# A gated attention block on eight cores: value matmuls a group later, and the last two groups' tail put in another order

### What does this kernel compute?

```python
# 16 batches, 256 queries, 256 keys, model width 256, 16 heads of 16
def xattn(q_tokens, kv_tokens, mask):                       # full softmax attention
    scores = einsum('bhqd,bhkd->bhqk', q, k) / sqrt(16)
    scores = where(mask == 0, -1e9, scores)
    out = einsum('bhqk,bhkd->bhqd', softmax(scores), v)
    return out @ Wo.T + bo
def ffn(lhs, rhs):                                          # int8 product
    lhs_scale = max(amax(abs(lhs), rows), 1e-12) / 127      # one per row
    rhs_scale = max(amax(abs(rhs), columns), 1e-12) / 127
    acc = round(lhs / lhs_scale) @ round(rhs / rhs_scale)
    return acc * lhs_scale * rhs_scale
x = x + tanh(g_xattn) * xattn(layernorm(x), ctx, mask)
x = x + tanh(g_ffn) * ffn(layernorm(x), rhs)
```

### What does the change do?

The values of groups 1 to 5 are asked for four slots later (group 0 stays at slot 12), and ScalarE copies the strips correspondingly later. Groups 6 and 7 become one part for transposing and normalising, and group 7's value matmuls stand ahead of batch 0's projection, whose second half follows the transposes of the last part. The residual of batch 1 is copied into the PSUM bank by VectorE, in place of two matmuls with the identity; GpSimd prepares it ahead of the output weight. ScalarE, in place of VectorE, rounds batch 0 and copies the second half of the last transposed attention; its sums of squares of batch 0 come behind that.

```diff
-VALUES_AFTER = 10
-LATE_VALUES = (0,)
+VALUES_AFTER = 14
+EARLY_VALUES = (0,)
...
-        strip_bank = [s1[0], s1[1], s1[0], mix, s1[2]]
+        strip_bank = [s1[0], s1[1], s1[0], s1[2]]
...
-            return G * g + VALUES_AFTER + (2 if g in LATE_VALUES else 0)
+            return G * g + VALUES_AFTER - (2 if g in EARLY_VALUES else 0)
-        PARTS = ((0, 0, (0, 1)), (0, 1, (2, 3)), (1, 0, (0, 1)), (1, 1, (2,)), (1, 1, (3,)))
+        PARTS = ((0, 0, (0, 1)), (0, 1, (2, 3)), (1, 0, (0, 1)), (1, 1, (2, 3)))
...
GpSimd
             prepare_x(0)
+            prepare_x(1)
             pool.wait_ge(sm["wo_summed"], 1)
...
-            prepare_x(1)
...
ScalarE
                 act.wait_ge(sm["last_transposed"], 1)
                 act.activation(attn_t[1][:, 1, 0:P], last_bank[0][:, 0:P], ACT.Identity,
                                bias=param[:, 7:8]).then_inc(sm["last_ready_a"], 1)
+                act.wait_ge(sm["last_transposed"], 2)
+                act.activation(attn_t[1][:, 1, P:2 * P], last_bank[1][:, 0:P], ACT.Identity,
+                               bias=param[:, 7:8]).then_inc(sm["last_ready_b"], 1)
+
+            def round_first_rows():
+                act.wait_ge(sm["magic_ready"], 1)
+                act.wait_ge(sm["steps_ready"], 1)
+                for t in range(T):
+                    act.activation(y_round[0][:, t], centred0[:, t], ACT.Identity, bias=magic[:, 0:1],
+                                   scale=to_steps[0][:, t:t + 1]).then_inc(sm["rounded"], 1)
...
-                    if n == max_slot(g + 2):
+                    if n == (max_slot(g + 3) if g not in EARLY_VALUES else values_slot(g) + 1):
                         evacuate_strip(g)
...
             evacuate_strip(6)
             evacuate_attn(0, 0)
             evacuate_attn(0, 1)
-            sum_squares(0)
             evacuate_strip(7)
             evacuate_attn(1, 0)
             evacuate_last()
+            sum_squares(0)
+            round_first_rows()
             sum_squares(1)
             evacuate_first_y()
...
VectorE
+            def place_last_residual():
+                dve.wait_ge(sm["probs_ready"], HEADS)
+                dve.wait_ge(sm["xc_ready"], (T + 1) * B)
+                for t in range(T):
+                    dve.tensor_copy(o_bank[B - 1][t].rearrange("p t s -> p (t s)")[:, 0:D + 1],
+                                    xc[B - 1][:, t]).then_inc(sm["residual_placed"], 1)
...
             normalise(1)
+            place_last_residual()
             normalise(2)
+            normalise(3)
             centre()
-            normalise(3)
             find_amax(0)
-            normalise(4)
             find_step(0)
-            evacuate_last()
-            round_rows(0)
             find_amax(1)
             find_step(1)
             round_rows(1)
...
TensorE
-            def start_last_residual():
-                pe.wait_ge(sm["probs_ready"], HEADS)
-                pe.wait_ge(sm["xc_ready"], (T + 1) * B)
-                for t in range(T):
-                    pe.matmul(with_mean(B - 1, t), ident[:], xc[B - 1][:, t], start=True, stop=False)
...
                 values(6)
                 transpose_attn(0, 0)
                 transpose_attn(0, 1)
+                values(GROUPS - 1)
                 transpose_strips(2)
                 project_out(0, 0)
+                transpose_strips(3)
+                transpose_attn(1, 0)
                 project_out(0, 1)
-                transpose_strips(3)
-                values(GROUPS - 1)
-                transpose_attn(1, 0)
-                transpose_strips(4)
-                start_last_residual()
                 transpose_last(0)
                 transpose_last(1)
                 project_out(1, 0)
```

More of the change, by code:

```diff
@@ L59, in build @@
         neg_magic = sb("neg_magic", [P, 1])
+        magic = sb("magic", [P, 1])
         neg_half = sb("neg_half", [P, T])
@@ L159, in mean_column @@
             return o_bank[b][t].rearrange("p t s -> p (t s)")[:, D:D + 1]
-        names = """pick_ready max_cleared wk_loaded wq_loaded wv_loaded wo_loaded params_loaded rows_loaded rhs_loaded
+        names = """magic_ready residual_placed pick_ready max_cleared wk_loaded wq_loaded wv_loaded wo_loaded params_loaded rows_loaded rhs_loaded
             consts_ready ident_ready ones_ready gates_ready
@@ L274, in _ @@
                                pattern=[[-1, P]], channel_multiplier=1).then_inc(sm["ident_ready"], 1)
+            pool.memset(magic[:], MAGIC).then_inc(sm["magic_ready"], 1)
             pool.memset(neg_max[:], 0.0).then_inc(sm["max_cleared"], 1)
@@ L410, in sum_squares @@
                         act.wait_ge(sm["amax_done"], T * b + t + 1)
+                        act.wait_ge(sm["squares_done"], T + t)
                     act.activation(squares[:, t], residual(b, t), ACT.Square,
@@ L537, in normalise @@
                                       ALU.mult).then_inc(sm["attn_ready"], 1)
[L539 to L543, removed]
             def sum_bias():
@@ L579, in round_rows @@
                 for t in range(T):
-                    if b == B - 1:
-                        dve.wait_ge(sm["squares_done"], T * b + t + 1)
+                    dve.wait_ge(sm["squares_done"], T * b + t + 1)
                     dve.tensor_scalar(y_round[b][:, t], residual(b, t), to_steps[b][:, t:t + 1], MAGIC,
@@ L714, in transpose_rhs @@
                 pe.wait_ge(sm["rhs_rounded"], DH)
-                pe.wait_ge(sm["strips_ready"], 3)
+                pe.wait_ge(sm["strips_ready"], 2)
                 transpose(rhs_bank, rhs_round, sm["rhs_transposed"])
@@ L721, in spread_rhs_scale @@
                 pe.wait_ge(sm["ones_ready"], 1)
-                pe.wait_ge(sm["strips_ready"], 4)
+                pe.wait_ge(sm["strips_ready"], 3)
                 for f in range(DH):
@@ L800, in values @@
                     pe.wait_ge(sm["strips_ready"], g)
-                    if g == 3:
+                    if g == 2:
                         pe.wait_ge(sm["rhs_q_ready"], 1)
-                    elif g == 4:
+                    elif g == 3:
                         pe.wait_ge(sm["rhs_scale_ready"], 1)
@@ L819, in transpose_strips @@
                     pe.wait_ge(sm["attn_ready"], T)
-                elif n == 4:
+                elif n == 3:
                     pe.wait_ge(sm["attn_t_ready"], DH)
@@ L838, in transpose_last @@
             def transpose_last(t):
-                pe.wait_ge(sm["attn_ready"], T * 4 + t + 1)
+                pe.wait_ge(sm["attn_ready"], T * 3 + t + 1)
                 pe.transpose(last_bank[t][:, 0:P], attn[B - 1][:, t, P:2 * P], ident[:]).then_inc(sm["last_transposed"], 1)
@@ L855, in project_out @@
                     pe.wait_ge(sm["probs_ready"], HEADS - 2)
+                elif b == B - 1:
+                    pe.wait_ge(sm["residual_placed"], T)
                 pe.wait_ge(sm["attn_t_ready"], 2 * b + p + 1)
@@ L858, in project_out @@
                     last = pe.matmul(with_mean(b, t), attn_t[b][:, p, t * P:(t + 1) * P], wo_centred[:, p],
-                                     start=(b == 0 and p == 0), stop=(b == 0 and p == DH - 1))
+                                     start=(b == 0 and p == 0), stop=(b == 0 and p == DH - 1),
+                                     skip_group_check=(b == B - 1))
                     if p == DH - 1:
@@ L865, in project_last @@
                 pe.matmul(with_mean(B - 1, t), attn_t[B - 1][:, DH - 1, t * P:(t + 1) * P], wo_centred[:, DH - 1],
-                          start=False, stop=True).then_inc(sm["o_projected"], 1)
+                          start=False, stop=True, skip_group_check=True).then_inc(sm["o_projected"], 1)
             def transpose_y(b, t):
@@ L870, in transpose_y @@
                 if b == 0:
-                    pe.wait_ge(sm["attn_ready"], T * 5)
+                    pe.wait_ge(sm["attn_ready"], T * 4)
                 for d in range(DH):
@@ L888, in slots @@
                         scores_by_query(n, masked)
-                    for g in LATE_VALUES:
+                    for g in EARLY_VALUES:
                         if n == values_slot(g):
@@ L915, in slots @@
                     for g in range(GROUPS - 2):
-                        if n == values_slot(g) and g not in LATE_VALUES:
+                        if n == values_slot(g) and g not in EARLY_VALUES:
                             values(g)
```

### Where does the old version spend its time?

How to read it: one execution, slowest core, us unless ns; L and a number is a source line. 1 busy time by engine, 2 the same in 40 slices (tenths; PEclk the granted TensorE clock), 3 DMA queues, 4 the chain that set the end, 5 groups by cost and what they waited for, 6 DMA issues and landing times.

```text
span 68.9 us, 1394 instructions; the slowest of 8 cores (67.3 to 68.9 us)
## 1 busy us (share of the span) xinstructions
PE 56.9 (83%) x496; PEld 41.5 (60%) x496; DVE 42.6 (62%) x104; ACT 35.8 (52%) x80; POOL 26.2 (38%) x51
## 2 busy tenths in 40 slices
PE   5996699789999997989897997989998999957000
PEld 5995688465766674737565582756657748843000
DVE  0045547998939699876859376692534479776800
ACT  3410055233325877695969779595995272344000
POOL 5946000570000000091004991006999489267100
PEclk9999999999999999999999999999999999999995
DMA  0779997885627764786000000000000000000440
GB/s 0 167 224 285 236 362 257 305 281 193 211 75 218 246 225 121 269 303 225 10 0 0 0 5 0 0 10 0 0 0 0 0 0 10 0 0 5 152 152 19
DMA packets 7065, 7.86 MB, mean 114 GB/s; under 512 B 912, under 2 KB 5648, under 8 KB 7056
## 3 DMA queue, kind: packets, MB, share of 16 engines
q1 hardware_dynamic: 6480, 7.34, 33.1%
q10 hardware_dynamic: 576, 0.40, 1.8%
HBM read 3.02 MB, written 0.52 MB: 51 GB/s over the span
## 4 chain that ended last, share of the span: by engine, by line
PE 56%; DVE 15%; ACT 10%; DMA 5%; issue 5%; POOL 1%; DVEq 1%; ACTq 0%
PE mix L809 11%; PE s L748 7%; PE s L772 5%; DMA x_in<-in_x 5%; PE s L660 5%; ACT probs L362 5%; PE s L858 4%; PE s L789 4%; PE s L777 3%; DVE xn L489 3%; DVE neg_max L524 3%; PE mix L691 3%; PE s L824 2%; DVE stats L479 2%; DVE q_lo L494 2%
## 5 line engine op out<-in xcount | busy, mean ns | idle before, releaser
L524 DVE TENSOR_REDUCE neg_max<-s 128x2 f32<-128x512 f32 x32 | 20.6, 688 | 7.5 <-PE s L748 6.8
L362 ACT ACTIVATE probs<-s 128x512 f32<-128x512 f32 x32 | 16.6, 604 | 1.8 <-PE s L777 1.6
L809 PE MATMUL mix<-probs,v_ones 128*32 128x256 f32 x112 | 7.5, 385 | 1.9 <-ACT probs L362 1.9
L748 PE MATMUL s<-k_stack,q_stack 64*128 64x256 f32 x64 | 7.9, 322 | 0.6 <-DVE neg_max L524 0.5
L748 PEld LDWEIGHTS s<-k_stack,q_stack 64*128 64x128 f32 x64 | 4.9, 185 | 4.3 <-issue 2.9
L772 PE MATMUL s<-max_row,pick 64*128 64x512 f32 x32 | 7.4, 451 | 0.0
L698 PE MATMUL s<-const-bfloat16-1.0 128*128 128x128 bf16 x66 | 6.6, 287 | 0.8 <-PEq L1000 0.8
L698 PEld LDWEIGHTS s<-const-bfloat16-1.0 128*128 128x128 bf16 x66 | 6.3, 136 | 0.8 <-issue 0.7
L777 PEld LDWEIGHTS s<-q_stack,k_stack 64*128 64x128 f32 x64 | 6.2, 185 | 0.6
L777 PE MATMUL s<-q_stack,k_stack 64*128 64x256 f32 x64 | 6.4, 276 | 0.0
L291 POOL TENSOR_SCALAR rhs_diag<-ident,rhs_amax 128x128 f32<-128x128 f32 x2 | 0.7, 372 | 13.9 <-DVE rhs_amax L518 13.9
(11 more groups left out here) (120 smaller groups left out, 97.7 us busy)
## 6 DMA issues: line engine op xcount, KB each, us to landing
k_stack<-k_hi SPq DMA_DIRECT2D x8, 128.0 KB, 2.5
k_stack<-k_lo SPq DMA_DIRECT2D x8, 128.0 KB, 2.1
q_stack<-q_lo SPq DMA_DIRECT2D x8, 128.0 KB, 2.4
q_stack<-q_hi SPq DMA_DIRECT2D x6, 128.0 KB, 2.1
x_in<-in_x SPq DMA_DIRECT2D x2, 256.0 KB, 5.2
ctx_in<-in_ctx_t SPq DMA_DIRECT2D x2, 256.0 KB, 5.5
mask_in<-in_mask SPq DMA_DIRECT2D x2, 256.0 KB, 6.9
out<-res SPq DMA_DIRECT2D x3, 128.0 KB, 2.2
```

The source lines that it names most:

```text
L362: act.activation(probs[:, i % PROBS], s2[i % S2_BANKS][:], ACT.Exp, scale=SCALE).then_inc(sm["probs_ready"], 1)
L524: dve.tensor_reduce(neg_max[:, g, :, c], s1[i % S1_BANKS][:], AXX, ALU.max, negate=True).then_inc(sm["s1_reduced"], 1)
L748: last = pe.matmul(s1[(i + j) % S1_BANKS][:, qt], qs[b][rows, f, c, qt * P:(qt + 1) * P], ks[b][rows, f, c], start=True, stop=not masked)
L809: last = pe.matmul(values_bank[g][STRIP * j:STRIP * (j + 1), 0], va[b][:, kt, h + j], probs[:, (G * g + j) % PROBS, kt], start=(kt == 0), ...
```

### How fast was the old version?

| | before |
|---|---|
| time, median of 3 runs | 70.0 us (69.88 to 70.21) |
| the profiled execution: its time | 70.68 us |
| its span, slowest of 8 cores | 68.9 us (cores 67.3 to 68.9) |
| TensorE matmul busy | 56.9 us, 83% |
| VectorE busy | 42.6 us, 62% |
| ScalarE busy | 35.8 us, 52% |
| GpSimd busy | 26.2 us, 38% |
| mean granted TensorE clock of the cores | 0.979 to 0.998 |

### What did the forecast say?

The prediction took TensorE to set the pace in the score-slot loop; 70.0 less 1.3 us (loop) and 0.7 us (tail) made 68.0 us, taken as 68.2 since some waits may only change their releaser, range 67.2 to 69.5.

### Faster or slower?

The edit saved 3.1% of the run time.

The changed kernel takes 67.84 us (median of 4 runs, 67.5 to 68.2) where the kernel before takes 70.03 us (median of 4): 0.9687 of its time, 95% interval 0.963 to 0.974, so 2.19 us less. The profiled execution took 68.2 us, with a span of 66.4 us on its slowest core.

A forecast was written before the change was run, and what follows sets the result against it.

The forecast's parts named there:

- The value matmuls' waits for exponentials vanish: Score-slot loop, TensorE: asking for values one group later removes five waits for exponentials ScalarE has just begun, 1.9 us in all.
- The rival: Loop: waits only become waits for VectorE and maxima, group 5's values add 1.07 us, tail loses its gain: 70.4 us; slower 0.09.
- The empty slot is worth 1.0 us: Loop: the slot that held group 1's values falls empty, worth about 1.0 us, as far as VectorE's idle time reaches.
- 0.35 us for each of the four later slots, 1.4 us in all: Loop: the four slots after the empty one give back some 0.35 us each, 1.4 us in all.
- Group 5's values come back with 1.07 us: Near the loop's end: group 5's value matmuls, 1.07 us, now stand among the last scores and add that time.
- The three terms: Loop: empty slot 1.0 us, four later slots 1.4, less group 5's 1.07; net about 1.3 us earlier at the slots' end.
- Batch 1's projection ends 1.1 us sooner after the loop: Tail, TensorE: without two residual matmuls (1.03 us) and the last strip's wait (0.37 us), the projection ends about 1.1 us sooner.
- ScalarE's queue gives back 0.3 to 0.5 us: Tail: batch 0's later centring and its rounding on ScalarE ahead of batch 1's squares cost 0.3 to 0.5 us of the gain.
- the rounding's move to ScalarE: Tail: batch 0's rounding, 0.61 us on VectorE, goes to ScalarE right ahead of batch 1's squares and the 0.68 us pass.
- the other reason given: Tail: batch 0 is centred later than before, so not all of the projection's gain reaches the end; no size of its own.
- The tail is worth 0.7 us in all: Tail: of the projection's 1.1 us, 0.7 us is taken as left after ScalarE's queue gives back 0.3 to 0.5 us.
- Placing the residual costs VectorE nothing: Tail: VectorE's placing of batch 1's residual falls into idle time and costs nothing.

### Why was the prediction right in direction and size, and where its terms missed?

The prediction was 68.2 us, 67.2 to 69.5; 67.84 us was measured, 2.19 us below the kernel before. The main cause is the value matmuls of groups 1 to 5 moved one group later: with that move alone, on a core at the full clock, the stretch from the second transposed maxima to the transposed attention of batch 0 took 26.04 us in place of 27.46, exactly as in the changed kernel, while the stretch behind it stayed at 9.15 us (9.14 before). The new order of the tail is the rest: the second stretch, called the tail here, which ends at the ScalarE pass that makes batch 0's int8 rows, went to 8.26 us. The two parts, run alone at a lower granted clock, gave 0.9795 and 0.987 of the time before; the changed kernel gave 0.9616 (0.955 to 0.968) beside them, and their product is 0.967.

The lines on which the terms below rest, of the kernel before and then of the changed one; the other lines of the changed one stand with the result:

```profile
26.72 1.07 PE L809 MATMUL mix<-probs,v_ones 128*32 128x256 f32 x16
...
31.44 0.44 PE L789 MATMUL s<-ident,neg_max 128*128 128x128 f32 x2
...
47.47 0.44 PE L789 MATMUL s<-ident,neg_max 128*128 128x128 f32 x2
...
51.30 0.65 PE L835 MATMUL s<-ident,attn 128*128 128x128 f32 x4
...
54.26 0.43 DVE L557 TENSOR_TENSOR centred<-s,xc 128x256 f32<-128x256 f32 x1 [1.05 <-POOL xc L314]
...
58.54 1.03 PE L865 MATMUL s<-wo_centred,attn_t 128*128 128x257 f32 x4
...
59.18 0.86 DVE L567 TENSOR_REDUCE amax<-s 128x1 f32<-128x256 f32 x2 [0.43 <-PE s L865]
```

```profile
26.87 1.07 PE L822 MATMUL mix<-probs,v_ones 128*32 128x256 f32 x16
...
30.25 0.51 PE L761 MATMUL s<-k_stack,q_stack 64*128 64x256 f32 x4 [0.41 <-DVE neg_max L538]
30.76 0.44 PE L802 MATMUL s<-ident,neg_max 128*128 128x128 f32 x2
...
45.19 0.44 PE L802 MATMUL s<-ident,neg_max 128*128 128x128 f32 x2
```

- **The value matmuls' waits for exponentials vanish: right.** They were 1.9 us in five waits, and the changed kernel has none. The rival, that TensorE would wait for VectorE's maxima instead, came true for 0.4 us only: its waits for them rose from 0.5 to 0.9 us. VectorE's idle time had room for the shorter period: its own waits for TensorE's scores by query fell from 6.8 to 4.9 us in all, and did not vanish.
- **The empty slot is worth 1.0 us: a little less, 0.83 us.** From group 0's values to the fourth transposed maxima it took 4.72 us before (26.72 to 31.44) and 3.89 after (26.87 to 30.76); after, TensorE waits 0.41 us there for VectorE's maxima.
- **0.35 us for each of the four later slots, 1.4 us in all: 1.60 us.** From there to the last transposed maxima it took 16.03 us before (31.44 to 47.47) and 14.43 after (30.76 to 45.19).
- **Group 5's values come back with 1.07 us: right.** From the last transposed maxima to the transposed attention it took 3.83 us before (47.47 to 51.30) and 4.83 after (45.19 to 50.02), 1.00 us more. The three terms make 1.43 us, where 1.3 were forecast.
- **Batch 1's projection ends 1.1 us sooner after the loop: mis-sized, 1.68 us.** From the transposed attention to the last projection it was 7.24 us before (51.30 to 58.54) and 5.56 after (50.02 to 55.58). The two residual matmuls were worth 0.87 us on TensorE, not the 1.03 us of their overlapping records: with them alone put back, the last projection began 6.43 us after the transposed attention. TensorE had also stood idle for 0.36 us in that stretch (6.88 us busy of 7.24) and does so no more: 0.22 us ahead of batch 0's projection, and only 0.14 us at the last strip, where the forecast took the weight load's idle 0.37 us. The remaining 0.45 us is less busy time of the other transposes and projections in the new order; no run split it further.
- **ScalarE's queue gives back 0.3 to 0.5 us: the place was right, the size was not, 0.80 us of the 1.68.** Batch 1's maximum began 1.68 us sooner, like the projection (6.20 us into the stretch, 7.88 before), its squares only 0.98 us sooner (7.35 us, 8.33 before). So 0.70 us are lost where the forecast saw it, at batch 0's rounding on ScalarE (1.09 us), which stands ahead of the squares. The Trainium skill, page "TensorE: Matmul & The Clock Gate", section "Architectural detail: the array is 16× 32×32, not 1× 128×128", says that ScalarE's queue is strictly first in, first out; the trace agrees: batch 1's squares, whose maximum had begun at 56.22, follow the rounding at 57.37. The other 0.10 us lies between those squares and the int8 pass (0.91 us, 0.81 before): the changed code also makes each sum of squares of batch 1 wait until the one before it is done (`act.wait_ge(sm["squares_done"], T + t)`), which the forecast did not count, and the two begin 0.54 us apart (57.37 and 57.91; 0.44 before). No run took this wait out.
- **One reason given for it, the rounding's move to ScalarE: not borne out.** With the rounding alone on VectorE again, ahead of batch 1's maxima, the tail was 0.20 us longer, not shorter (9.31 against 9.11 us, both at a granted clock of 0.81), though VectorE's two roundings took 0.85 us there, 0.61 in the kernel before. What the traces point to is the other reason given, that batch 0 is centred later: 4.31 us after the transposed attention (50.02 to 54.33) where it was 2.96 (51.30 to 54.26), behind the normalising of the last part. So its maximum, step and rounding stand right ahead of batch 1's, whichever engine rounds; before the change batch 0 had been off the path. No run centred batch 0 earlier in the new tail, so this order is argued from the traces and not shown by a run.
- **The tail is worth 0.7 us in all: 0.88 us.** Its two terms were both too small, and their errors partly cancelled, so that the sum came this close is partly luck.
- **Placing the residual costs VectorE nothing: right for VectorE, and it was worth 0.62 us at the end.** The two copies take 0.76 us between idle times of 1.01 and 1.29 us. With the two matmuls alone back on TensorE the tail took 8.88 us at the full clock, 8.26 without them. Of the 0.87 us taken from TensorE 0.62 arrive, by a way that the prediction did not have: TensorE's last transposes release ScalarE's copy of them, and batch 0's squares and rounding stand behind that copy in ScalarE's order.

### What carries over to other kernels?

Where an engine that sets the pace waits for something just begun elsewhere, ask for it one period later and count three things apart: the waits that go, the slot that falls empty (only as far as the next engine's idle time reaches), and the work that returns at the end. In a tail with two batches, work shifted on the engine that was last is worth only what the next chain leaves of it: here 1.68 us on TensorE became 0.88, because the other batch's rounding now stood ahead in ScalarE's order. An instruction that waits for one engine holds back everything behind it in its own engine's order, so a delay can arrive through work that seems unrelated.

### What did the runs show of the hardware that was not expected?

Rounding a 128x256 tile took ScalarE 592 ns (two in a row 1.09 us), with scale and bias both read from SBUF, where VectorE took 347 ns for the same tile (two in a row 0.61 us) and ScalarE's own squares of it took about 0.41 us. The Trainium skill, page "ScalarE: Activation LUTs", section "What ACT_TABLE_LOAD costs", gives 186 ns and 0.833 ns an element, and some 93 ns for each operand read per partition; that is 585 ns here (an estimate from the page), and the trace agrees.

When VectorE rounded that tile while GpSimd ran its 2.30 us pass over the same rows (60.18 to 62.48, two instructions, the second from 61.3), the two roundings took 379 and 554 ns in place of 346 to 348. The Trainium skill, page "SBUF — State Buffer", section "Who interferes with whom", states that VectorE, in its two-port modes, and GpSimd share a pair of ports that one of them holds alone, for a whole instruction. The trace agrees in part at most: the second rounding was longer by 0.21 us, but it began at 61.4 and was over by 61.95, while GpSimd's second instruction still ran. No run here kept GpSimd away, so the cause is not shown.
